# First attention: steps of the token choice and the norms' statistics placed elsewhere within the units

### What does this kernel compute?

```python
# layer 0 attention: 16 query heads, 4 key/value heads, head size 64, causal, rotary
scores = jnp.einsum('bkgqd,bkpd->bkgqp', qg, k) * scale
scores = jnp.where(causal, scores, jnp.float32(-1e+30))
probs = jax.nn.softmax(scores, axis=-1)
out = jnp.einsum('bkgqp,bkpd->bkgqd', probs, v)
x = x + ga * (out @ Wo)
h = _layernorm(x) * (1 + cb) + sb
# layer 0 feed-forward: each of 8 experts takes its 128 best tokens of 512
scores = jnp.einsum('ntd,ed->nte', h, gate_w)
probs = jax.nn.softmax(scores, axis=-1)
g, m = jax.lax.top_k(probs.transpose(0, 2, 1), 128)
```

### What was edited?

The list of steps gets two more places in each turn. `between` stands behind the maxima of unit n+1 and ahead of the scores of n+2; `behind` stands behind the scores of n+2 and ahead of the values of n-1. The statistics and centring of the next row's first norm go from `late_side` of turns 4 and 5 to `behind` of turns 1 and 3, those of the previous row's second norm from `side` of turns 13 and 14 to `behind` 13 and `between` 14. The choice's 23 steps, at `late_side` of turns 0, 1, 4, 5, 8, 9, ... of batch row 5 on, go to `between` and `behind` of turns 1, 2, 5, 5, 6, 7, 9, 9, 10, 11 of each row.

```diff
-        def attention(order_of_units, first, side, late_side, end):
+        def attention(order_of_units, first, side, between, behind, late_side, end):
...
                 if n + 1 < len(st):
                     add("maxima", u=st[n + 1])
+                for f in between.get(n, []):
+                    f()
                 if n + 2 < len(st):
                     scores(st[n + 2])
+                for f in behind.get(n, []):
+                    f()
                 if n:
                     add("values", u=st[n - 1])
...
-                for k, step in ((4, STAT), (5, CENTER), (8, V0), (11, Q0 + 1)):
+                for k, step in ((1, STAT), (3, CENTER)):
+                    behind.setdefault(n + k, []).append(prepare_steps[b + 1][step])
+                for k, step in ((8, V0), (11, Q0 + 1)):
                     late_side.setdefault(n + k, []).append(prepare_steps[b + 1][step])
...
-                for k, f in ((0, out0), (4, out1), (8, out2), (12, out3), (13, stat_f), (14, center_f), (15, norm_f)):
+                for k, f in ((0, out0), (4, out1), (8, out2), (12, out3), (15, norm_f)):
                     side.setdefault(n + k, []).append(f)
+                behind.setdefault(n + 13, []).append(stat_f)
+                between.setdefault(n + 14, []).append(center_f)
...
             if b == HALF + 1:
+
+                places = [(1, behind), (2, between), (5, behind), (5, behind), (6, between), (7, behind), (9, behind),
+                          (9, behind), (10, between), (11, behind)]
                 for k, f in enumerate(select(0)):
-                    late_side.setdefault(n + 4 * (k // 2) + k % 2, []).append(f)
+                    at, where = places[k % len(places)]
+                    where.setdefault(n + k // len(places) * NU + at, []).append(f)
```

More of the change, by code:

```diff
@@ L625, in all_x @@
                 add("xload", b=b)
-        side, late_side = {}, {}
+        side, between, behind, late_side = {}, {}, {}, {}
         for b in range(B):
@@ L653, in build @@
         order0 = [(q, i, k0) for q in range(2 * KP) for i, k0 in ((3, 0), (1, 4), (2, 0), (0, 4))]
-        attention(order0, first, side, late_side, barrier)
+        attention(order0, first, side, between, behind, late_side, barrier)
         def split_prob(half):
```

### Where does the old version spend its time?

The page is one execution under the profiler, slowest core; times in us unless marked ns, Lnnn a source line. Parts: engine busy times, 40 slices in busy tenths (PEclk is TensorE's granted clock), DMA queues, the critical chain, the costliest instruction groups (busy, mean ns, idle before and its releaser), DMA issues.

```text
span 2062.9 us, 76647 instructions
## 1 busy us (share of the span) xinstructions
PE 1789.3 (87%) x34928; PEld 1320.2 (64%) x34928; DVE 1147.4 (56%) x2282; ACT 707.5 (34%) x1073; POOL 785.9 (38%) x759
## 2 busy tenths in 40 slices
PE   6899999999888988898998897979888887977994
PEld 4667776666666666564634675766665665766883
DVE  4656656566666665675166554645564545544224
ACT  2333344334333332343401342323332332333331
POOL 2454655555545542324511232313232232014442
PEclk9999999999999999999998998999898999999997
DMA  9500000000000000300120313122131313024666
GB/s 303 171 2 2 2 2 2 2 2 2 2 2 2 2 2 2 104 1 1 46 33 5 81 32 77 44 64 71 37 80 35 73 36 80 19 61 132 196 209 183
DMA packets 81043, 113.48 MB, mean 55 GB/s; under 512 B 9485, under 2 KB 63505, under 8 KB 80288
## 3 DMA queue, kind: packets, MB, share of 16 engines
q1 hardware_dynamic: 71376, 97.16, 17.4%
q0 software_dynamic: 4544, 8.54, 1.2%
q10 hardware_dynamic: 4800, 2.89, 0.5%
HBM read 83.25 MB, written 45.68 MB: 63 GB/s over the span
## 4 chain that ended last, share of the span: by engine, by line
PE 45%; DVE 15%; issue 8%; POOL 2%; ACT 2%; DMA 1%; another core or an unknown queue 1%; POOLq 0%; DVEq 0%; SPq 0%; ACTq 0%
PE psum L1137 42%; DVE colmax L2042 2%; DVE colmax L1884 2%; DVE ctx_sum L1896 1%; DVE rowmax L2050 1%; PE psum L1493 1%; DMA arena<-in_pack 1%; DVE raw L1872 1%; DVE rowmax L1891 1%; ACT arena L1630 1%; DVE arena L1857 1%; DVE stats L1844 1%; DVE prob L1936 1%; ACT prob L1613 1%
## 5 line engine op out<-in xcount | busy, mean ns | idle before, releaser
L1137 PE MATMUL psum<-arena 128*32 128x32 f32 (+8 forms) x10552 | 602.9, 251 | 83.1 <-issue 56.2
L1137 PEld LDWEIGHTS psum<-arena 128*32 128x32 f32 (+4 forms) x10552 | 468.6, 126 | 188.0 <-issue 115.1
L1630 ACT ACTIVATE arena<-psum 128x1024 f32<-128x1024 f32 (+1 forms) x192 | 169.5, 883 | 359.6 <-PE psum L1137 285.1
L1137 PE MATMUL psum<-prob,ffw 128*32 128x128 f32 x5120 | 209.8, 283 | 39.8 <-DVE rowmax L1891 37.5
L2042 DVE TENSOR_REDUCE colmax<-psum 128x256 bf16<-128x768 f32 (+2 forms) x160 | 178.4, 1115 | 84.0 <-PE psum L1137 58.4
L1137 PE MATMUL psum<-neg_ident,rowmax 128*32 128x128 bf16 (+3 forms) x4352 | 214.3, 252 | 9.8 <-issue 8.7
L1884 DVE TENSOR_REDUCE colmax<-psum 128x512 bf16<-128x2048 f32 (+2 forms) x96 | 168.5, 1755 | 76.1 <-PE psum L1137 76.1
L1645 ACT COPY ctx_sum<-psum 128x384 f32<-128x384 f32 x128 | 61.4, 479 | 416.7 <-PE psum L1137 377.0
L2050 DVE TENSOR_REDUCE rowmax<-psum 128x2 bf16<-128x256 f32 (+1 forms) x192 | 98.1, 511 | 189.5 <-PE psum L1137 189.4
L2279 POOL TENSOR_TENSOR arena<-ctx_sum 128x256 f32<-128x256 f32 x128 | 95.6, 747 | 248.3 <-DVE ctx_sum L1896 237.6
L1137 PEld LDWEIGHTS psum<-prob,ffw 128*32 128x32 f32 x5120 | 142.3, 113 | 71.4 <-DVE rowmax L1891 59.6
(11 more groups left out here) (266 smaller groups left out, 2569.2 us busy)
## 6 DMA issues: line engine op xcount, KB each, us to landing
arena<-in_pack SPq DMA_DIRECT2D x39, 578.0 KB
sent<-in_empty SPq DMA_DIRECT2D x9, 2112.0 KB, 35.6
arena<-qk_parts SPq DMA_DIRECT2D x96, 128.0 KB
q_copies<-arena SPq DMA_DIRECT2D x32, 256.0 KB
prob<-q_copies SPq DMA_DIRECT2D x128, 64.0 KB, 3.3
qk_parts<-arena SPq DMA_DIRECT2D x16, 384.0 KB, 3.8
arena<-sent SPq DMA_DIRECT2D x39, 132.0 KB
ffw<-in_L_w SPq DMA_DIRECT2D x1, 2048.0 KB, 10.0
```

The source lines that it names most:

```text
L1137: return pe.matmul(o, lhsT, rhs, start=start, stop=stop, skip_group_check=True)
L1630: act.activation(probs_of(i)[:, :, h0 * P:(h0 + nh) * P], slot(n)[:, 0:(i + 1) * W].rearrange("p (j c) -> p j c", c=W), ACT.Exp, scale=HD1 ...
```

### How long did it take before?

| what | before |
|---|---|
| median of the timed runs | 2060.58 us |
| profiled execution, its own time | 2064.68 us |
| span of its trace | 2062.9 us |
| TensorE matmul busy | 1789.3 us (87%) |
| VectorE busy | 1147.4 us (56%) |
| ScalarE busy | 707.5 us (34%) |
| GpSimd busy | 785.9 us (38%) |

### What was expected?

The prediction took TensorE as pacing the first attention, waiting mostly for VectorE's row maxima. Gains of 12 us (choice), perhaps 3 us (statistics and centring) and 1 to 2 us (clock), together 16 us, gave 2045 us, range 2035 to 2055 us.

### Did it help?

New time over old: 0.9769, so faster.

The changed kernel takes 2013.28 us, the median of 4 runs (2011.47 to 2016.95), against 2059.61 us for the kernel before (4 runs): a ratio of 0.9769, 95% interval 0.9742 to 0.9796, so 46 us less. The forecast was 2045 us, with a range of 2035 to 2055 us.

What follows compares the result with a forecast made beforehand.

Steps and rivals of the forecast that it cites:

- the engine: First attention: TensorE sets the pace, busy 94.78 of 100 us over 340 to 440 us at a granted clock of 1.00.
- the wait: First attention: TensorE mostly waits for row maxima, 8.7 us in 400 us without the token choice, 24.3 in 295 with it.
- the direction: Whole kernel: faster by over 0.5% at chance 0.72, within 0.5% at 0.24, slower by over 0.5% at 0.04.
- VectorE's own idle time: First attention: VectorE waits 75.8 us ahead of reciprocals and 26.9 us ahead of the widest column maxima; moved steps fit there.
- The feared way to the other side: Moved steps hold up GpSimd's chain, TensorE waits for column maxima; half a microsecond at some 40 places makes 2066 us.
- the statistics and centring: First attention, all batches: moving these norm steps recovers perhaps 3 us of the remaining waits.
- excess waiting for row maxima: Choice's stretch of the attention: TensorE's waits exceed those without the choice by about 18 us, 12 taken as recovered.
- the third that was written off: Choice's stretch: only 12 of about 18 us recovered, as long steps would now delay column maxima or a reciprocal.
- the clock: First attention: TensorE's clock, 0.98 over 640 to 740 us, returns to 1.00 and gives another 1 to 2 us.

### Why the forecast of 2045 us was wrong, and the measured 46 us were gained

**The main cause.** The first attention runs through 128 turns, 16 for each of its batch rows 0 to 7, and the token choice stands in rows 5 to 7. TensorE sets the pace, and both its value matmuls and its shift (the subtraction of the row maxima) wait for one 0.67 us reduction on VectorE, the row maxima. What VectorE does between its reciprocal of the sums and that reduction delays TensorE; the change took the choice's steps and the norms' statistics and centring out of that gap. The most direct evidence is one run that added ten copies of one choice step to a batch row: at the new places the row took 93.7 us, as without them, behind the reciprocal 99.3 us in place of 93.5. The attention fell from 785.1 to 740.7 us, and of these 44.4 us TensorE stood still 30.7 us less and was busy 13.7 us less with the same matmuls; in rows 5 to 7 its granted clock rose from 0.96 to 1.00.

**Right: the engine, the wait, the direction.** The forecast named the row maxima as what TensorE waits for and said that the steps would stand in VectorE's own idle time. In rows 5 to 7 the wait for row maxima fell from 22.0 to 3.0 us, and over 120 us to the attention's end VectorE's idle time ahead of the reciprocals fell from 75.8 to 46.1 us. The feared way to the other side, TensorE waiting for column maxima instead, stayed small: those waits rose by 1.5 us in rows 5 to 7 (1.7 to 3.2) and by 0.7 us ahead of them.

**Wrong, 1: the statistics and centring.** The forecast put their move at 3 us in all batch rows, and gave no reason for the size. With them moved alone TensorE stood still 15.7 us less, 7.2 us in rows 0 to 4 and 8.5 us in rows 5 to 7; on top of the choice's move they are worth 14.5 us. The profile before held the hint: 8.7 us of waits for row maxima in 400 us that were nearly free of the choice, by which an estimate for the 785 us of the attention is 17 us. In the changed kernel those 8.7 us are 2.5.

**Wrong, 2: the choice's waits were counted by one kind.** Of the 18 us of excess waiting for row maxima in the choice's stretch the forecast took 12, because long steps would now delay column maxima or a reciprocal. With the choice moved alone that size came out: 15.2 us less for row maxima, 3.6 us more for column maxima, 11.6 us in all. This is in part luck, as no row of the profile gave the third that was written off, and with both moves the column maxima took back only 1.5 us. But TensorE had also waited 2.1 us for the copy that opens the choice and 1.7 us for the one that ends it, and both waits are gone. The choice's move alone took 16.2 us of standing still, and 15.0 us on top of the other move. The windows of the profile before show the whole without a list of kinds: TensorE idle for 5.2 us in 100 us without the choice and for 11.9 us with it, an estimate of 20 us for 295 us, the centring stacked there included.

**Wrong, 3, the largest miss in proportion: the clock.** The forecast gave 1 to 2 us to the clock. TensorE's busy time fell by 13.7 us, 11.3 of them in rows 5 to 7. The 0.98 that the forecast read at 640 to 740 us was the mean of one stretch with few drops; row 7, from 726 us on and so nearly all behind that stretch, held 7.6 of the 11.3 us, at a clock of 0.91. In that row the next row's projections are missing, so TensorE has less work around a wait. Its turn 6 had a wait of 3.1 us ahead of it, then a granted clock of 0.66 over the turn; the same 120 matmuls were busy 8.54 us, and 5.93 us with the choice moved alone. That run also answers the objection that row 7's thin load by itself slows the clock: the same load ran there at 1.00.

**What the sum should have been.** 15.7 us for the statistics and centring, 15.0 us for the choice and 13.7 us of busy time make the 44.4 us of the attention, against 3, 12 and 1 to 2 us forecast. Behind the attention the two traces differ by 4 us (1238.1 and 1234.1 us from the last row maxima to the end of the span), in code that the change doesn't touch; among all the traces of this study that stretch lay between 1225.3 and 1241.4 us.

**How the gain divides.** With statistics and centring moved alone the attention was 22.2 us shorter and the kernel took 2035.3 us; with the choice moved alone it was 27.2 us shorter, at 2036.9 us. They overlap by 5 us. Before the change turn 14 of rows 5 and 6 held a choice step and a centring of 3.25 us ahead of the row maxima, and turns 14 and 15 together took 15.4 us, against 13.7 or 11.9 us with one of them gone and 12.1 or 12.4 us with both; that is most of the overlap, and the rest is open. Of what the choice adds in rows 5 to 7, 7.5 us come with the choice of turns and 14.4 us from the place within the turn: with the choice's steps at their new turns but behind the reciprocal these rows took 287.5 us, against 295.0 and 273.1 us. Of the 7.5 us, 6.3 are in row 7, which at the new turns holds 3 choice steps in place of 7. These figures rest on one trace of each kernel; the timed runs, each kernel's with a spread of 11 to 18 us, agree in direction but can't divide the gain. By the medians nearly all of it is the place: 2034.2 us with the steps behind the reciprocal at the new turns, 2035.3 us at the old ones, 2013.3 us in the changed kernel.

**Left open.** When exactly a wait brings the clock down was not separated: a wait of 2.05 us in row 5 was followed by matmuls at half rate, and the next one of 2.06 us, 11 us later, was not. Nor does the sum of the waits give it: with the choice behind the reciprocal at its new turns TensorE stood still 27.3 us in rows 5 to 7, against 14.3 us in the changed kernel, and was busy only 1.3 us longer.

### What carries over to other kernels?

Side work on a helper engine should be placed by what it stands ahead of, not by how busy the engine is: find the short operation that the pacing engine waits for, and keep everything out of the gap before it. Size such a change by the pacing engine's idle time and its busy time against a clean stretch of the same loop, as a list of the largest waits leaves out the small ones and the clock. Look at the last iterations by themselves: here the last batch row, without the next row's projections, lost the most to the clock.

### What did the runs show of the hardware?

- TensorE's granted clock fell from 2.4 to 1.2 GHz for single stretches of 3 to 6 us after it had stood still: it was 0.51 over 606.26 to 609.65 us, behind a wait of 2.05 us, and 0.52 over 764.09 to 770.30 us, behind one of 3.10 us. Value matmuls of the same kind behind the scores of turn 13 of row 5, before and then after (start, us, operation, in brackets the idle time ahead):

```profile
603.82 0.39 PE L1137 MATMUL psum<-causal,ident_bf 128*128 128x256 bf16 x2
606.26 1.08 PE L1137 MATMUL psum<-prob,ffw 128*32 128x128 f32 x16 [2.05 <-DVE rowmax L1891]
```

```profile
589.96 0.39 PE L1150 MATMUL psum<-causal,ident_bf 128*128 128x256 bf16 x2
590.28 0.65 PE L1150 MATMUL psum<-prob,ffw 128*32 128x128 f32 x16
```

  Sixteen matmuls took 1.08 us in place of 0.65 us. The Trainium skill, TensorE: Matmul & The Clock Gate, Part 1, says that a gate on the array's clock is set by how busy the engine has recently been, and that it knows only full and half rate. The trace agrees on the two rates; that both stretches came behind a wait fits the rest, but a wait of 2.06 us was followed by none.
- The centring, four operations on 128x128, took 1.42 us in one place (560.49 us) and 3.25 us in another (613.49 us). In the long case GpSimd ran two rotary products of 1.30 and 1.26 us inside it (613.51 and 614.89 us), in the short one a product of 0.80 us. The Trainium skill, SBUF — State Buffer, Who interferes with whom, says that some VectorE operations, this kind among them, can share a port pair with GpSimd that only one of them holds at a time. The two durations fit that, but no run here took GpSimd's work away. At its new place behind the scores the centring still takes up to 3.12 us; while it did so at 345.48 us, TensorE waited for nothing between 344.41 and 351.81 us.
- The part behind the attention, the same code in each kernel, took 1225.3 to 1241.4 us in six traces, and four runs of one kernel lay between 2020.45 and 2038.02 us.
